# Order of adds, gather and scatters in the first tile of each expert of a mixture-of-experts kernel

### Which function is being tuned?

```python
logits = h2 @ Wr + br
topv = jax.lax.top_k(logits, TOP_K)[0]            # TOP_K = 2
kmask = logits >= topv[..., -1:]
w = jax.nn.softmax(jnp.where(kmask, logits, -jnp.inf), axis=-1)
mid = jax.nn.gelu(jnp.einsum('bsd,edf->bsef', h2, e_w1) + e_b1, approximate=False)
eo = jnp.einsum('bsef,efd->bsed', mid, e_w2) + e_b2     # E = 8, F = 1024, D = 256
moe = jnp.einsum('bse,bsed->bsd', w, eo)
return moe + a
```

### Which lines change?

In each expert's first tile, GpSimd issues the gather for the next tile before the four scatters of the next expert's list, where before the scatters stood ahead of the gather. GpSimd no longer waits for those scatters and signals (`may_load`); SyncE waits on the scatters' own semaphore (`enlisted`).

```diff
@@ SyncE
                 def load_list(e, k, n):
 
-                    sp.wait_ge(may_load.sem, may_load.at(e))
+                    sp.wait_ge(enlisted.sem, enlisted.at(e))
                     sp.wait_ge(T_ps.sem, T_ps.at(n))
                     sp.dma_start(li[:, :, :], list_part(e, k)).then_inc(li_in.sem, 16)
@@ GpSimd
-                def listed_all(e):
-
-                    pool.wait_ge(enlisted.sem, enlisted.at(e))
-                    pool.nop().then_inc(may_load.sem, 1)
-
                 enlist(0)
...
-                listed_all(0)
-
...
                     add_rows(before)
+                    load_rows(before + 1)
                     if not last:
                         enlist(e + 1)
-                    load_rows(before + 1)
-                    if not last:
-                        listed_all(e + 1)
                     with pool.Fori(1, mine) as k:
                         tile(k)
```

More of the change, by code:

```diff
@@ L1471, in decoder_kernel @@
             enlisted = bsig("enlisted", 16 * TB)
-            may_load = bsig("may_load")
             block = back.enter_context(nc.Block())
```

### What did one profiled run look like?

How to read it: one execution, slowest core, us unless ns; L and a number is a source line. 1 busy time by engine, 2 the same in 40 slices (tenths; PEclk the granted TensorE clock), 3 DMA queues, 4 the chain that set the end, 5 groups by cost and what they waited for, 6 DMA issues and landing times. The chain is left out here.

```text
span 1665.8 us, 30701 instructions
## 1 busy us (share of the span) xinstructions
PE 1394.8 (84%) x10140; PEld 1136.0 (68%) x10141; DVE 953.6 (57%) x2662; ACT 651.7 (39%) x1555; POOL 632.2 (38%) x545
## 2 busy tenths in 40 slices
PE   4598998998998998999988787527988999898891
PEld 2476666765766765766756555327988998898891
DVE  1445466467467466556655443226765777676674
ACT  1114434444344344354354343123444444444434
POOL 0102013434334335226214672643444454445343
PEclk9797998999999999999998786559999999999996
DMA  4200000000000000000001000044243334324227
GB/s 151 67 7 13 7 14 26 8 14 25 6 13 25 6 13 26 6 13 26 6 1 26 2 1 26 14 86 91 41 89 49 86 46 92 90 40 92 39 45 214
DMA packets 89137, 68.47 MB, mean 41 GB/s; under 512 B 36616, under 2 KB 82312, under 8 KB 89032
## 3 DMA queue, kind: packets, MB, share of 16 engines
q0 software_dynamic: 24768, 21.30, 8.2%
q1 hardware_dynamic: 43128, 33.02, 6.9%
q10 hardware_dynamic: 21184, 13.45, 3.4%
HBM read 44.10 MB, written 24.41 MB: 41 GB/s over the span
## 5 line engine op out<-in xcount | busy, mean ns | idle before, releaser
L159 POOL DMA_INDIRECT lists<-pairs,slot x288 | 281.6, 978 | 121.1 <-issue 93.5
L771 ACT ACTIVATE exp_scores<-ps,negmax_heads 128x256 f32<-128x256 f32 (+1 forms) x512 | 170.2, 430 | 254.0 <-DVE negmax_heads L1000 254.0
L1629 ACT ACTIVATE mid<-ps,b_of_expert 128x256 f32<-128x256 f32 x304 | 143.8, 475 | 287.6 <-PE ps L1764 275.9
L1000 DVE TENSOR_REDUCE negmax_heads<-ps 128x2 f32<-128x512 f32 (+1 forms) x192 | 123.6, 685 | 198.6 <-PE ps L1308 198.1
L1778 PE MATMUL ps<-w_hi,mid_hi 128*128 128x256 f32 x608 | 179.0, 294 | 31.4 <-DVE mid_lo L1696 31.4
L1778 PE MATMUL ps<-w_lo,mid_hi 128*128 128x256 f32 x608 | 175.2, 288 | 0.0
L1778 PE MATMUL ps<-w_hi,mid_lo 128*128 128x256 f32 x608 | 173.6, 286 | 0.0
L1320 PE MATMUL ps<-ident_sb,exp_scores 128*128 128x128 f32 x768 | 133.9, 302 | 46.3 <-DVE PT L1023 41.9
L1320 PEld LDWEIGHTS ps<-ident_sb,exp_scores 128*128 128x128 f32 x768 | 98.2, 155 | 98.6 <-issue 40.3
L1562 POOL DMA_INDIRECT h_gathered<-h_rows,list_in x78 | 78.0, 1000 | 220.0 <-DMA list_in<-lists 198.7
L1569 POOL DMA_INDIRECT r_rows<-y,list_out x80 | 134.2, 1677 | 55.0 <-issue 46.9
(11 more groups left out here) (208 smaller groups left out, 2804.3 us busy)
## 6 DMA issues: line engine op xcount, KB each, us to landing
raw_weights<-w ACTq DMA_DIRECT2D x24, 256.0 KB, 8.8
raw_odd<-w ACTq DMA_DIRECT2D x24, 256.0 KB
lists<-pairs,slot POOLq DMA_INDIRECT x288
x_tok<-x SPq DMA_DIRECT2D x8, 512.0 KB, 3.4
h_rows<-h2n_tok SPq DMA_DIRECT2D x8, 512.0 KB, 3.0
r_rows<-x_plus_a SPq DMA_DIRECT2D x8, 512.0 KB
r_tok<-r_rows SPq DMA_DIRECT2D x8, 512.0 KB, 7.5
out<-r_tok SPq DMA_DIRECT2D x8, 512.0 KB, 3.9
```

Source lines behind the costliest of these rows:

```text
L159: pool.indirect_dma_start(lists, bass.IndirectOffsetOnAxis(dst[:, j:j + 1], 0), pairs[:, j, :], None).then_inc(sem, 16)
L771: ins = act.activation(p2[:, s % 2, i, h * L:(h + 1) * L], ps[:, i, h * L:(h + 1) * L], ACT.Exp, bias=nm4[:, s % 2, i, h:h + 1])
L1000: dve.tensor_reduce(nm4[:, s % 2, i, 0:n], ps[:, i, :].rearrange("p (h k) -> p h k", h=n), AX.X, ALU.max, negate=True).then_inc(s_nm.sem, 1)
L1629: act.activation(mid[:, f % RING, :], ps[:, f % RING, 0:TE], ACT.Gelu, bias=b1e[:, j, f:f + 1]).then_inc(mid_sb.sem, 1)
```

### How long did it take before?

| what | value |
|---|---|
| median of 3 runs | 1669.71 us (1669.02 to 1673.63) |
| the profiled execution: its time, its span | 1667.66 us, 1665.8 us |
| busy share of the span: TensorE, VectorE, ScalarE, GpSimd | 84%, 57%, 39%, 38% |
| a tile inside an expert, 1193.24 to 1205.07 | 11.83 us, TensorE busy 11.83, granted clock 1.00 |
| the tile in which scatters are issued, 1216.88 to 1233.64 | 16.76 us, TensorE busy 14.90, granted clock 1.00 |
| the tile after it, 1233.64 to 1248.04 | 14.40 us, TensorE busy 11.16, granted clock 0.88, DMA share 0.72, 188 GB/s |
| the tile after that, 1248.04 to 1259.50 | 11.46 us, TensorE busy 11.46, granted clock 1.00 |
| list_out load: issue to landing, least / median / most | 1.8 / 1.9 / 9.9 us |
| list_in load: the same | 1.8 / 1.8 / 9.8 us |

### Faster or slower?

Change in run time: +2.0%.

The kernel became slower: 1705.24 us median (1699.78 to 1710.43, 4 runs) against 1671.67 us for the kernel before on the same chip (1669.02 to 1676.06, 4 runs), a ratio of 1.0198 with a 95% interval of 1.0157 to 1.0239. The profiled execution after has a span of 1708.6 us, granted clock 0.887 (0.905 before).

A forecast was written before the change was run, and what follows sets the result against it. The prediction took TensorE to bound the expert stage, stalled at expert changes by late lists: at most about 27 us saved less about 11 given back, so 1669.7 - 16 = 1654 us, range 1641 to 1664.

The forecast's parts named there:

- What bounds the kernel: Expert stage: TensorE bounds it at 11.8 us a tile, except where experts change and it waits for VectorE's casts.
- the old stall: At expert changes: both lists arrive some 5 us late beside the scatters; gathering first saves at most about 27 us.
- asks near 1243 and gets it near 1245: Tile after the moved scatters: VectorE asks for the output list about 5 us earlier than 1247.77 and now waits.
- 1 to 4 us given back at each of six changes: At expert changes: the output list load, held behind adds and scatters, returns about 11 us of the gain.
- The sum: Over the expert stage: a gain of 27 less about 11, 16 us, taken from 1669.7 us.
- The weight loads beside the scatters: Tile after the gather: the output list loads beside the weight loads, DMA share 0.72, within the 1 to 4 us.
- The dropped signal costs little: GpSimd at expert changes: no longer signalling costs it little, as the next adds came right behind the gather anyway.
- The other side: Tile of the weight loads: scatters hold adds and both lists, stall grows 1 us a change: 1676 us; slower, chance 0.05.

### Why was the prediction wrong?

The prediction said 1654 us, faster; the kernel took 1705.24 us, slower by 2.0%.

**The main cause.** The change puts the four 1 KB scatters of an expert's list ahead of the adds that the next output list load must wait for. The scatters take long to complete even when nothing else runs: with the change's order but the old wait kept, at a change of expert without weight loads, GpSimd waited 12.21 us after the last scatter, at 1 GB/s of traffic. The adds' own completion comes only after theirs: at one change of expert in the kernel after, the last scatter landed at about 1312.2 and the adds at 1313.8 and 1316.1, some 13 us after their issue. With the new order and the old wait, where the scatters have landed before the adds are issued, adds took 3.5 to 8.8 us (median 3.9). ScalarE, which may load the list only then, stands 72.9 us in 6 waits where it did not wait for adds before, and TensorE's wait for VectorE's casts grows from 31.4 to 68.3 us, about the 36.8 us by which the expert stage grew. Two runs show it: with the adds issued ahead of the scatters 21.7 of the 36.8 us went away (ratio to the kernel before 1.0058 instead of 1.0198), and with no scatters at all the kernel took 1630.22 us (ratio 0.9705).

**What bounds the kernel, and the old stall: right for one list of two.** The prediction read that VectorE waited for `list_out`, and TensorE for VectorE, because the list loads ran beside the scatters. With the gather first the slowest `list_out` load landed after 2.1 us instead of 9.9. That stall went away. The gather's list, `list_in`, came late one tile further on: its slowest load took 17.1 us instead of 9.8.

**VectorE "asks near 1243 and gets it near 1245", 1 to 4 us given back at each of six changes: this step failed.** The prediction issued the adds near 1240, behind the scatters, and let them land some 3 us later, in time for a list load that VectorE would wait 2 us for. Measured, the two adds behind the scatters took 10.2 to 17.0 us to land (median of the two) at six of the seven changes, and 6.9 at the other. Where they were issued by 1304.5, ScalarE waited 12.71 us, until about 1316, and the last of them landed 21 us after the first scatter's issue (1295.14). Over the stage TensorE waited 68.3 us, nearly all of it in seven waits, one for each change of expert, of 4.2 to 14.1 us.

The traces of before gave a warning but not the number: over six of the changes the gather's list came 7.3 to 13.3 us after the first scatter's issue (13.3 from 1277.88 to 1291.13, a change at which VectorE stood 8.01 us). The prediction read one change, 10.2 us, charged it to list loads alone, and gave the adds no part of it. That change was also the mildest in the kernel after: ScalarE did not wait for the adds there, and the three tiles around it took 43.71 us instead of 42.62. The sum has a slip of its own: the middle of 1 to 4 us at six changes is 15 us, where 11 was used; this is small beside the rest.

**The weight loads beside the scatters, part of the same 1 to 4 us: also too small.** With the weight loads cut to one eighth the stage of the kernel after was 18.9 us shorter, that of the kernel before only 2.8. Before, at all changes but the first, the weight pieces were issued after the last scatter, though not always after its landing; after, all eight are issued beside the scatters and the adds. By these two single traces about 16 of the 36.8 us are this meeting. The first cost does not need it: at the last change of expert, with no weights loading, ScalarE still waited 10.2 us for the adds and the tile took 21.28 us. There the loss by the change was small, though, as the old order had its own stall of 18.38 us: the tile and the next one took 35.63 us instead of 33.06.

**The dropped signal costs little: right for the old order.** Dropped alone it made no difference (ratio 0.9997, 0.9961 to 1.0034). The reason given, that the next adds came right behind the gather anyway, held at only two of seven changes; at the others the adds had stood 3.4 to 6.7 us, at no cost to the stage (507.80 us without the wait, 506.97 with it). In the new order it helps: with GpSimd's wait kept the kernel took 1739.92 us (ratio 1.0342), since the adds then are not issued until the scatters have landed.

**The other side was named, with too small a price.** The strongest way to a slower kernel was given as scatters holding adds and lists in the tile of the weight loads, 1676 us, with a chance of 0.05. It was the mechanism that came true: adds and `list_in` were held in that tile. Its price of 1 us a change was taken from a stall of 5 us rather than from the completion time of the scatters; measured, the stage grew by 36.8 us over seven changes, 5.3 each.

A rule of the Trainium skill bears on this. The page "DMA: Bandwidth & Descriptors", section "Queues, rings and completion order", states that a DMA's semaphore increment is a strongly ordered write that lands only after every earlier write from the same DMA engine, across its queues. The traces agree with it: in the kernel before, while almost nothing moved, list loads on the queues of SyncE and ScalarE landed after 9.8 and 9.9 us instead of 1.8 and 1.9; and in the kernel with the new order and the old wait, a list load on SyncE's queue landed at 1622.3, the last scatter, on GpSimd's queue, at 1622.2. That it is this rule, and not another cause common to the queues, no run here isolates. By this rule the order of issue decides which signals pay for the scatters, whichever queue they are on, and the prediction would have charged the adds with the full completion time. For the adds, which share GpSimd's queue with the scatters, the order within that queue may do as well: at the last change of the kernel after, their packets were still moving until about 1597.4, when the last scatter landed.

What stays open is why scatters of 128 pairs of 8 bytes land only some 3.9 us apart on nearly idle DMA engines, so that the last of four takes 11.6 us, and why the changes of expert differ so much. No run changed the addresses or the size of a scatter.

### What carries over to other kernels?

Before moving a slow DMA, list every semaphore that is signalled by a DMA issued after it, on any queue, and charge each with the slow one's full time to completion, read as first issue to last landing and not as issue time or traffic. Moving it takes the wait off one signal and puts it on the next, so it pays only where the following signals have that much slack; here the adds had about none, since ScalarE asks for them at the end of the same tile. The better of the two places still costs 46 us of 1670 here (the stage took 506.97 us with the scatters there, 460.55 without them), and the third one tried, behind the adds, was no better (ratio 1.0058). So the larger gain would lie in having fewer of them; no run tried that short of leaving them all out.

### What did the runs show of the hardware?

Small indirect scatters completed slowly with the DMA engines nearly idle: four of them landed some 3.9 us apart at 1 GB/s of traffic (the kernel with the new order and the old wait, 1606.59 to 1622.2). Loads on other queues are late with them. The DMA view of the kernel before from 1271 to 1285 us (busy tenths and GB/s in 40 slices, and the two list loads with us to landing):

```profile
DMA  0000028106600009990099951000000000000111
GB/s 0 0 0 0 0 59 257 59 0 140 211 24 0 0 3 79 146 141 6 0 53 94 149 76 6 0 0 2 1 0 0 0 0 0 0 0 1 3 3 2
...
list_in<-lists SPq DMA_DIRECT2D x1, 2.0 KB, 9.8
list_out<-lists ACTq DMA_DIRECT2D x1, 2.0 KB, 9.9
```

Traffic ends with the adds near 1280; the scatters, issued from 1277.88 to 1282.75, hardly show in it, yet the two list loads, 2 KB each, take five times their usual time.

A stall also costs time after it has ended. In the kernel after TensorE stood 10.45 us at the change of expert near 1300, until 1320.40, and the granted clock of the stretches from 1317 to 1322 and from 1325 to 1329 reads 0.50 (1.2 GHz) and then 1.00 (2.4 GHz) again:

```profile
1317.00:1322.00 5.00, 1.60 (x7) 1.61 (x8) 3.75 (x12) 1.45 (x4) 3.56 (x3) 0.50 0.20 53
1325.00:1329.00 4.00, 4.00 (x36) 4.00 (x35) 1.96 (x6) 2.01 (x5) 0.00 (x0) 1.00 0.16 24
```

The tile after the stall took 14.29 us, the same stretch without scatters 11.80; part of these 2.5 us is the tail of the stall, up to 1320.40, and part the clock. This also works in favour of whatever shortens a stall.
